# Low halves of the attention keys made by TensorE in PSUM instead of by VectorE

## The chip, the cores and the metric

The kernel runs on one core of a Trainium2 chip. The metric is the device time of one execution in microseconds (us), the median of several runs. A core has five engines that run side by side: TensorE (PE in the profile, its weight loads apart as PEld), VectorE (DVE), ScalarE (ACT), GpSimd (POOL) and SyncE (SP, which issues the DMAs here).

## The reference

Four images of 32 by 32 tokens with 64 channels pass a convolution and state-scan block (the Mamba-like layer), then plain attention of the layer-normed tokens with themselves, then a mixture of eight experts. Only the attention matters here:

```python
def _L1_attn_ref(x):
    attn = jnp.einsum('bnd,bmd->bnm', x / TEMPERATURE, x)
    attn = jax.nn.softmax(attn, axis=-1)
    return jnp.einsum('bnm,bmd->bnd', attn, x)
...
t = t + _L1_attn_ref(_ln_t(t))
t = t + _L1_ffn_ref(_ln_t(t), ...)
```

Queries, keys and values are one tensor, the normed tokens v (1024 tokens of 64 channels for each of the four images, called batches below).

## The kernel before, in words

Each engine has its own program, written out in order; semaphores tie them together. Batches are pipelined by hand: `step(b)` runs the attention and the experts of batch b while the scan of batch b+1 goes on beside it, in a loop of two steps and one more written out, with a tail for the last batch.

The scores need more than half precision, so each key is split in a high half (4096 times v, rounded to 16 bits) and a low half (what the rounding left). Two tiles of 128 rows hold them: `keys_hl` has the high halves in rows 0 to 63 and the low ones in rows 64 to 127, `keys_lh` the other way round. A score unit (`scores`, lines 727 and 728) is two 16-bit matmuls, `keys_hl` with `keys_hl` and with `keys_lh`.

The keys of a batch are made in one place of the program, four times in all:

1. VectorE ends the layer norm, writing v twice side by side into `v1` in float32 (line 1141).
2. TensorE turns `v1` into PSUM tile `pB`, eight transposes of 128 by 128 (`keys`, line 713), a semaphore (`t1_made`) after each four, that is for each half of the tokens.
3. For each half ScalarE rounds rows 0 to 63 into `keys_hl` (line 411) and rows 64 to 127 into `keys_lh` (line 413).
4. VectorE makes the two low halves, 4096 times `pB` minus the rounded rows (line 1151), four instructions in a batch.

On TensorE what follows `keys` in a step is `experts_tokens` of the batch before, twice (lines 796 and 800: the bias of the experts and the sums turned back by float32 matmuls with the identity as moving operand), then `b0_rows` (line 541, four records of 512 columns), then the four first score units. In the first of the four places, ahead of the loop, only `b0_rows` stands between `keys` and the scores; in the last there is no `b0_rows`. On VectorE `keys` is followed by `finished` (line 1213, it waits for each half of `experts_tokens`), then, where there is a batch to come, by `softplus` (line 1010), `scan_inputs` (line 1019, it needs `b0_rows`) and `forward_inputs`, which in its middle waits for TensorE's `count` (line 634, a small matmul behind the first score units; VectorE reads it on line 1032). ScalarE goes on to the exponentials of the scores (`weights`, line 420).

Of the kernel before, what the change touches and what calls it, by code (L numbers as in the profile page):

```python
# [10 lines left out]
F16 = mybir.dt.float16  # L11
I32 = mybir.dt.int32
ALU = mybir.AluOpType
ACT = mybir.ActivationFunctionType
AX = mybir.AxisListType

B, H, W, C = 4, 32, 32, 64
# [3 lines left out]
P = 128  # L21
J = L // P
# [8 lines left out]
KEY_SCALE = 4096.0  # L31


def hybrid_block(nc, x, w_in, conv_w, conv_b, w_xproj, w_dt, b_dt, A_log, D_param, ln_w, ln_b, w_out,
# [4 lines left out]
    with ExitStack() as ctx:  # L39
        def sb(name, shape, dt=F32):  # L40
            return ctx.enter_context(nc.sbuf_tensor(name, shape, dt))

        def pb(name, shape):
            return ctx.enter_context(nc.psum_tensor(name, shape, F32))

        def sem(name):
            return ctx.enter_context(nc.semaphore(name))
# [14 lines left out]
        ident = sb("ident", [P, P])  # L62
# [3 lines left out]
        rest = sb("rest", [NS, DI])  # L66
        eps_c = sb("eps_c", [P, 1])
        rank = sb("rank", [P, J, E])
        wconv_pair = sb("wconv_pair", [P, 3, DI])
        wconv_last = sb("wconv_last", [P, 3, DI])  # L70
        wxT = sb("wxT", [DTR, DI])
# [29 lines left out]
        def big(name):  # L101
# [37 lines left out]
        v1 = sb("v1", [P, J, 2 * C])  # L139

        keys_hl = sb("keys_hl", [P, L], F16)
        keys_lh = sb("keys_lh", [P, L], F16)
# [18 lines left out]
        pA, pB, pC, pD = (pb(n, [P, L]) for n in ("pA", "pB", "pC", "pD"))  # L161
# [14 lines left out]
            sc_made probs_ready att_made oT_ready o_made x3_vec n3_ready t2_made xT2_ready lg_made gate_vec gate_d  # L176
            gate_e gate_ready gateT_made gateT_ready xg_ready xgT_made xgT_ready sum_made yT_ready
            moe_made half_done x_done stored
            x_turned q_turned g_turned live_delta live_w live_bc live_decay live_vec live_clear live_sum norm_vec""".split()
        s = {n: sem(n) for n in names}  # L180
        x_loaded = [sem(f"x_loaded{b}") for b in range(B)]
        block = ctx.enter_context(nc.Block())
# [28 lines left out]
        def sums_of(hh):  # L211
            return pC[:, hh * HALF + 2 * P:hh * HALF + 4 * P]

        def half(hh):
            return slice(hh * HALF, hh * HALF + HALF)
# [74 lines left out]
        def _(act):  # L290
# [117 lines left out]
            def keys(b):  # L408
                for hh in range(2):
                    act.wait_ge(s["t1_made"], 2 * b + hh + 1)  # L410
                    act.activation(keys_hl[0:C, half(hh)], pB[0:C, half(hh)], ACT.Copy,
                                   scale=KEY_SCALE).then_inc(s["keys_high"], 1)
                    act.activation(keys_lh[C:P, half(hh)], pB[C:P, half(hh)], ACT.Copy,
                                   scale=KEY_SCALE).then_inc(s["keys_high"], 1)

            def weights(b, first, end):
                for u in range(first, end):
# [120 lines left out]
        def _(pe):  # L538
# [78 lines left out]
            def b0_rows(b):  # L617
                rows(pA, w_b0[:], of(xa, b)).then_inc(s["b0_made"], 1)

            def c0_rows(b):  # L620
                pe.wait_ge(s["db_ready"], b + 1)
                rows(pA, w_c0[:], of(xa, b)).then_inc(s["c0_made"], 1)
# [5 lines left out]
            def count(b, beside):  # L628
                pe.wait_ge(s["dead_ready"], b + 1)
                if beside:  # L630
                    pe.wait_ge(s["keys_low"], 4 * b)
                else:
                    pe.wait_ge(s["c_copied"], b + 1)
                pe.matmul(pB[:, 0:1], mean_d[:], dead[:], start=True, stop=True).then_inc(s["dead_counted"], 1)
# [73 lines left out]
            def keys(b):  # L708
                for j in range(J):
                    if j % (J // 2) == 0:  # L710
                        pe.wait_ge(s["v1_ready"], 2 * b + j // (J // 2) + 1)
                        pe.sem_inc(s["pe_seen"], 1)
                    last = pe.transpose(pB[:, j * P:j * P + P], v1[:, j, :], ident[:])  # L713
                    if j in (J // 2 - 1, J - 1):
                        last.then_inc(s["t1_made"], 1)

            def scores(b, units):
                for m, hh in units:
                    u = UNIT_ORDER.index((m, hh))
                    if u < 3:  # L720
                        pe.wait_ge(s["keys_low"], 4 * b + 2 + 2 * hh)
                    if u >= 2:
                        pe.wait_ge(s["probs_ready"], UNITS * b + u - 1)
                    own = keys_hl[:, m * P:m * P + P]
                    bank = pD[:, half(u % 2)]

                    pe.matmul(bank, own, keys_hl[:, half(hh)], start=True, stop=False)  # L727
                    pe.matmul(bank, own, keys_lh[:, half(hh)], start=False, stop=True).then_inc(s["sc_made"], 1)  # L728
# [63 lines left out]
            def experts_tokens(b, hh):  # L792
                pe.wait_ge(s["yT_ready"], 2 * b + hh + 1)
                pe.wait_ge(s["gateT_ready"], b + 1)
                pe.sem_inc(s["pe_seen"], 1)
                pe.matmul(sums_of(hh), gateT[:],
                          bias_blk[:, hh * J // 2:(hh + 1) * J // 2, :].rearrange("k (a i) c -> k i a c", a=2),
                          start=True, stop=False)
                for i in range(2):
                    last = pe.matmul(sums_of(hh)[:, i * P:i * P + P], yT[:, (hh * 2 + i) * P:(hh * 2 + i) * P + P],  # L800
                                     ident[:], start=False, stop=i == 1)
                last.then_inc(s["moe_made"], 1)
# [33 lines left out]
            projected_tokens(0)  # L836
            front_rest(B - 1)
            pe.wait_ge(s["front_read"], 4 * B)
            keys(0)
            pe.wait_ge(s["c_copied"], 2)  # L840
            b0_rows(1)

            def step(b, more):
                scores(b, UNIT_ORDER[0:4])
                for m in range(J):
                    if m == 1:
                        count(b + 1, True)
                    if m == 2:
                        c0_rows(b + 1)
                    if m == 3:  # L850
                        sum_rows(b + 1)
                    if m + 2 < J:
                        attended(b, m, m + 1)
                        scores(b, UNIT_ORDER[2 * m + 4:2 * m + 6])
                attended(b, J - 2, J)
                directions(b + 1, (0,))
                attended_tokens(b)
                directions(b + 1, (1,))
                if more:
                    pe.wait_ge(s["g_ready"], 4 * b + 8)  # L860
                    pe.sem_inc(s["pe_seen"], 1)
                    delta_rows(b + 2, pA)
                directions(b + 1, (2, 3))
                live_rows(b + 1, more)
                router_rows(b)
                logits(b)
                direct(b + 1)
                if more:
                    pe.wait_ge(s["pos_ready"], b + 3)
                variance(b + 1)  # L870
                gate_columns(b)
                turned(b, 0)
                turned(b, 1)
                if more:
                    next_bc_rows(b + 2)
                turned(b, 2)
                turned(b, 3)
                projected(b + 1)
                turned(b, 4)
                turned(b, 5)  # L880
                projected_tokens(b + 1)
                turned(b, 6)
                turned(b, 7)
                experts(b, 0)
                experts(b, 1)
                keys(b + 1)
                experts_tokens(b, 0)
                experts_tokens(b, 1)
                if more:
                    pe.wait_ge(s["c_copied"], b + 3)  # L890
                    b0_rows(b + 2)
# [27 lines left out]
        def _(dve):  # L919
            def on(name, at):  # L920

                def done(ins):
                    ins.then_inc(s[name], 1)
                    dve.wait_ge(s[name], at)
                return done
# [61 lines left out]
            dve.wait_ge(s["a_exped"], 1)  # L987
            on("a_ready", 1)(dve.tensor_scalar(a_neg[:], a_exp[:], -1.0, FMIN, ALU.mult, ALU.max))
            on("a_ready", 2)(dve.tensor_reduce(a_slow[:], a_neg[:, 1:NS], AX.X, ALU.max))
            dve.tensor_scalar(center[:], ident[:], -1.0 / DI, None, ALU.add).then_inc(s["d4_ready"], 1)  # L990
            dve.wait_ge(s["d4_ready"], 2)
            group_norm(1)
# [152 lines left out]

            def keys(b):
                for hh in range(2):
                    for k, (part, high, low) in enumerate(((slice(0, C), keys_hl, keys_lh),
                                                           (slice(C, P), keys_lh, keys_hl))):
                        dve.wait_ge(s["keys_high"], 4 * b + 2 * hh + k + 1)  # L1150
                        dve.scalar_tensor_tensor(low[part, half(hh)], pB[part, half(hh)], KEY_SCALE, high[part, half(hh)],
                                                 ALU.mult, ALU.subtract).then_inc(s["keys_low"], 1)

            def attended(b):

# [133 lines left out]
```

## Time and profile before

| | |
|---|---|
| median of three runs | 317.24 us (316.34 to 317.31) |
| the profiled execution | 316.02 us, of which 313.4 us is its span |
| mean granted clock of TensorE | 0.976 of full speed |
| TensorE busy | 270.9 us, 86% of the span |
| VectorE busy | 231.8 us, 74% |
| ScalarE busy | 186.3 us, 59% |
| GpSimd busy | 16.1 us, 5% |

Busy shares are means over the whole span. Matmuls are pipelined: the duration of one is the time from its start to its last result, and the distance between two starts is what it costs in a row of them. Of the span's 313.4 us the chain that ended last is TensorE for one half, VectorE and ScalarE for a fifth each.

### The profile page before, as it was taken

Reading aid. Unit: us, or ns where it says so; the run is one execution under the profiler, and the core shown is the slowest. Engines: PE = TensorE matmul, PEld = TensorE weight load, DVE = VectorE, ACT = ScalarE, POOL = GpSimd, SP = SyncE. Lnnn points to the kernel's source line nnn. Section 1 sums busy time; section 2 is a strip of 40 time slices with the busy share of each in tenths; the row PEclk is TensorE's granted clock in tenths of the full one; section 3 lists DMA queues with packets and bytes.
Section 4 is the critical chain, followed back from the end, with each engine's and each line's share of the span. In section 5 each row is a group of like instructions: output and inputs, shape, how many; then the busy total and the mean of one; then the engine's idle time right before and its main releaser. Section 6 shows DMA issues by size and latency. Waiting matters only on the chain.

```text
span 313.4 us, 3736 instructions
## 1 busy us (share of the span) xinstructions
PE 270.9 (86%) x1115; PEld 123.6 (39%) x1115; DVE 231.8 (74%) x502; ACT 186.3 (59%) x322; POOL 16.1 (5%) x18
## 2 busy tenths in 40 slices
PE   4598998797759999788999997889998779999896
PEld 3443433342233234436432363553223446323564
DVE  7564599961547998897989989798999977304571
ACT  1628982983297385886654868846384265562160
POOL 7000120000200000002000000110000000000000
PEclk9799999999979999999999999999999979999899
DMA  6200000000000000000000000000000000000000
GB/s 192 36 1 3 0 0 0 0 1 0 0 1 2 0 0 3 0 0 3 33 1 0 0 0 0 0 0 33 0 2 0 1 0 2 33 1 0 2 0 33
DMA packets 4343, 3.02 MB, mean 10 GB/s; under 512 B 2276, under 2 KB 3432, under 8 KB 4328
## 3 DMA queue, kind: packets, MB, share of 16 engines
q1 hardware_dynamic: 4328, 2.84, 3.1%
q8 instruction: 7, 0.11, 0.2%
q14 instruction: 8, 0.07, 0.1%
HBM read 1.79 MB, written 1.05 MB: 9 GB/s over the span
## 4 chain that ended last, share of the span: by engine, by line
PE 50%; DVE 22%; ACT 20%; issue 6%; DVEq 0%; POOL 0%; ACTq 0%; POOLq 0%
PE pA L541 7%; PE pC L737 7%; PE pC L588 5%; PE pB L668 4%; PE pD L727 4%; PE pD L728 3%; PE pB L697 3%; PE pD L772 2%; DVE ln_p L1126 2%; PE pC L762 2%; PE pC L596 2%; PE pB L713 2%; ACT db L346 2%; PE pB L541 2%; PE pC L800 2%
## 5 line engine op out<-in xcount | busy, mean ns | idle before, releaser
L420 ACT ACTIVATE probs<-pD 128x512 f32<-128x512 f32 x64 | 37.6, 593 | 35.7 <-PE pD L728 35.4
L737 PE MATMUL pC<-probs,v 128*64 128x512 f32 x128 | 34.5, 616 | 1.3 <-issue 0.6
L727 PE MATMUL pD<-keys_hl 128*128 128x512 f16 x64 | 24.6, 384 | 1.6 <-ACT probs L420 1.6
L728 PE MATMUL pD<-keys_lh,keys_hl 128*128 128x512 f16 x64 | 24.3, 379 | 0.0
L588 PE MATMUL pC<-xpad,wconv_pair 128*128 128x512 f32 x48 | 21.4, 596 | 0.8 <-DVE w_bc L985 0.7
L772 PE MATMUL pD<-ident,xpad 128*128 128x128 f32 x128 | 18.2, 284 | 2.6 <-issue 2.4
L1203 DVE TENSOR_TENSOR xpad<-xpad,gate 128x512 f32<-128x512 f32 x32 | 19.9, 685 | 0.1
L281 POOL TENSOR_TENSOR bcp_t<-hs 16x1024 f32<-16x1024 f32 x4 | 10.0, 2505 | 187.9 <-DVE x L1095 156.7
L443 ACT ACTIVATE probs<-pD 128x512 f32<-128x512 f32 x32 | 17.5, 593 | 2.6 <-PE pD L772 2.5
L772 PEld LDWEIGHTS pD<-ident,xpad 128*128 128x128 f32 x128 | 14.3, 144 | 11.9 <-issue 10.8
L727 PEld LDWEIGHTS pD<-keys_hl 128*128 128x128 f16 x64 | 6.2, 97 | 28.8 <-ACT probs L420 18.0
L668 PE MATMUL pB<-hs,center 128*128 128x512 f32 x32 | 15.3, 602 | 0.0
L788 PE MATMUL pC<-probs,expert 128*64 128x256 f32 x128 | 14.7, 382 | 0.0
L588 PEld LDWEIGHTS pC<-xpad,wconv_pair 128*128 128x128 f32 x48 | 8.9, 189 | 12.7 <-issue 11.3
L737 PEld LDWEIGHTS pC<-probs,v 128*64 128x64 f32 x128 | 6.6, 134 | 17.5 <-issue 17.4
L420 ACT ACTIVATION_READ_ACCUMULATOR probs<-pD 128x1 f32 x64 | 12.7, 198 | 0.0
L404 ACT ACTIVATE ln_l<-ln_v 128x8 f32<-128x8 f32 x8 | 1.7, 208 | 17.4 <-DVE ln_v L1132 17.4
L697 PE MATMUL pB<-q,wout 128*64 128x512 f32 x16 | 8.2, 1102 | 4.2 <-DVE q L1091 2.4
L541 PE MATMUL pA<-q,mean_d 128*128 128x512 f32 x16 | 7.8, 608 | 4.6 <-ACT q L388 4.6
L596 PE MATMUL pC<-xpad,wconv_last 64*128 64x512 f32 x48 | 11.4, 606 | 0.0
L1157 DVE TENSOR_REDUCE o_d<-o_s 128x8 f32<-128x16 f32 x4 | 0.7, 165 | 14.4 <-ACT probs L420 14.4
L713 PE MATMUL pB<-ident,v 128*128 128x128 f32 x32 | 5.6, 316 | 6.3 <-ACT zs L334 3.8
(218 smaller groups left out, 567.3 us busy)
## 6 DMA issues: line engine op xcount, KB each, us to landing
x_tok<-in_x_dram SPq DMA_DIRECT2D x4, 256.0 KB, 3.6
out_dram<-x SPq DMA_DIRECT2D x3, 256.0 KB, 2.0
out_dram<-x SPq DMA_DIRECT2D x2, 128.0 KB, 1.7
hs<-in_L_conv_conv_w_dram SPq DMA_DIRECT2D x2, 96.0 KB
hs<-in_L_conv_conv_w_dram SPq DMA_DIRECT2D x1, 192.0 KB
w_in<-in_L_conv_w_in_dram SPq DMA_DIRECT2D x2, 64.0 KB
expert<-in_L_ffn_expert_w_dram SPq DMA_DIRECT2D x2, 64.0 KB
bias_blk<-in_L_ffn_expert_b_dram SPq DMA_DIRECT2D x8, 2.0 KB
```

What stands on the lines that cost most here:

```text
L420: act.activation(probs[:, m, half(hh)], pD[:, half(u % 2)], ACT.Exp, scale=KEY_SCALE ** -2, accum_out=o_s[:, m, hh:hh + 1]).then_inc(s["pr ...
L443: act.activation(xgT[:, :, j * P:j * P + P], pD[:, half(j % 2)].rearrange("d (t p) -> d t p", p=P), ACT.Copy).then_inc(s["xgT_ready"], 1)
L541: last = pe.matmul(dst[:, half(hh)], lhsT, src[:, half(hh)], start=start, stop=stop)
L588: pe.matmul(pC[:, half(hh)], wconv_pair[:, dy, :], image_rows(slice(0, P), b, hh, dy, 0), start=dy == 0, stop=False)
L596: last = pe.matmul(pC[:, half(hh)], wconv_last[part[hh], dy, :], image_rows(part[hh], b, hh, dy, 2 - hh), start=False, stop=dy == 2)
L668: last = pe.matmul(pB[:, half(hh)], center[:], views[k][:, hh * H // 2:(hh + 1) * H // 2, :], start=first, stop=False)
L697: last = pe.matmul(pB[hh * C:hh * C + C, 0:HALF], wout[:], slots[:, hh * J // 2:(hh + 1) * J // 2, :], start=True, stop=True)
L727: pe.matmul(bank, own, keys_hl[:, half(hh)], start=True, stop=False)
L728: pe.matmul(bank, own, keys_lh[:, half(hh)], start=False, stop=True).then_inc(s["sc_made"], 1)
L737: last = pe.matmul(pC[hh * C:hh * C + C, 0:HALF], v1[:, m, 0:C], probs[:, m, half(hh)], start=m == 0, stop=m == J - 1)
L772: last = pe.transpose(pD[:, j % 2 * HALF + t * P:j % 2 * HALF + t * P + P], xg[j % (J // 2)][:, t * P:t * P + P], ident[:])
L1203: dve.tensor_tensor(xg[j % len(xg)].rearrange("p (e c) -> p e c", e=E), n3[:, j:j + 1, :].to_broadcast([P, E, C]), gate[:, j, :].unsqueeze ...
```

## The change

VectorE no longer makes the low halves. ScalarE first rounds all 128 rows of a half of `pB` into `keys_lh` in one instruction. TensorE then overwrites that half of `pB`: a 16-bit matmul of a new constant matrix `minus` (the identity times minus 1/4096) with the rounded rows, and four float32 matmuls of `v1` with the identity added on top, so that `pB` holds v minus its rounded value. ScalarE copies 4096 times that into the low rows of `keys_hl`, and, once VectorE has copied the high rows from `keys_lh` to `keys_hl`, into rows 0 to 63 of `keys_lh`. `low_parts` of the first half of the tokens stands behind `keys` on TensorE, that of the second half between the two `experts_tokens`; ahead of the loop both follow `keys`. `minus` is made once by VectorE during the setup. In the diff the first `keys` is ScalarE's, `low_parts` is TensorE's, and the last `keys` is VectorE's.

```diff
+        minus = sb("minus", [P, P], F16)
...
             def keys(b):
                 for hh in range(2):
                     act.wait_ge(s["t1_made"], 2 * b + hh + 1)
-                    act.activation(keys_hl[0:C, half(hh)], pB[0:C, half(hh)], ACT.Copy,
+                    act.activation(keys_lh[:, half(hh)], pB[:, half(hh)], ACT.Copy,
                                    scale=KEY_SCALE).then_inc(s["keys_high"], 1)
-                    act.activation(keys_lh[C:P, half(hh)], pB[C:P, half(hh)], ACT.Copy,
-                                   scale=KEY_SCALE).then_inc(s["keys_high"], 1)
+                for hh in range(2):
+                    act.wait_ge(s["lows_made"], 2 * b + hh + 1)
+                    act.activation(keys_hl[C:P, half(hh)], pB[C:P, half(hh)], ACT.Copy,
+                                   scale=KEY_SCALE).then_inc(s["keys_low"], 1)
+                    act.wait_ge(s["keys_copied"], 2 * b + hh + 1)
+                    act.activation(keys_lh[0:C, half(hh)], pB[0:C, half(hh)], ACT.Copy,
+                                   scale=KEY_SCALE).then_inc(s["keys_low"], 1)
...
+            def low_parts(b, hh):
+                pe.wait_ge(s["keys_high"], 2 * b + hh + 1)
+                pe.sem_inc(s["pe_seen"], 1)
+                pe.matmul(pB[:, half(hh)], minus[:], keys_lh[:, half(hh)], start=True, stop=False)
+                for j in range(hh * J // 2, (hh + 1) * J // 2):
+                    last = pe.matmul(pB[:, j * P:j * P + P], v1[:, j, :], ident[:], start=False,
+                                     stop=j % (J // 2) == J // 2 - 1)
+                last.then_inc(s["lows_made"], 1)
...
             pe.wait_ge(s["front_read"], 4 * B)
+            pe.wait_ge(s["minus_made"], 1)
             keys(0)
+            low_parts(0, 0)
+            low_parts(0, 1)
...
                 keys(b + 1)
+                low_parts(b + 1, 0)
                 experts_tokens(b, 0)
+                low_parts(b + 1, 1)
                 experts_tokens(b, 1)
...
+            dve.tensor_scalar(minus[:], ident[:], -1.0 / KEY_SCALE, None, ALU.mult).then_inc(s["minus_made"], 1)
             dve.tensor_scalar(center[:], ident[:], -1.0 / DI, None, ALU.add).then_inc(s["d4_ready"], 1)
...
             def keys(b):
                 for hh in range(2):
-                    for k, (part, high, low) in enumerate(((slice(0, C), keys_hl, keys_lh),
-                                                           (slice(C, P), keys_lh, keys_hl))):
-                        dve.wait_ge(s["keys_high"], 4 * b + 2 * hh + k + 1)
-                        dve.scalar_tensor_tensor(low[part, half(hh)], pB[part, half(hh)], KEY_SCALE, high[part, half(hh)],
-                                                 ALU.mult, ALU.subtract).then_inc(s["keys_low"], 1)
+                    dve.wait_ge(s["keys_high"], 2 * b + hh + 1)
+                    dve.tensor_copy(keys_hl[0:C, half(hh)], keys_lh[0:C, half(hh)]).then_inc(s["keys_copied"], 1)
```

## Rows read from the trace of the kernel before

**Rows 1.** The page: its first line, and the chain that ended last by engine.

```profile
span 313.4 us, 3736 instructions
...
PE 50%; DVE 22%; ACT 20%; issue 6%; DVEq 0%; POOL 0%; ACTq 0%; POOLq 0%
```

**Rows 2.** The chain, 145 to 175 us: start, us on the chain, what.

```profile
147.95 0.14 issue
148.09 1.23 PE pB L713 x8
149.32 0.63 PE pC L796 x2
...
151.85 1.72 PE pA L541 x4
...
158.31 0.12 PE pB L634 x2
```

**Rows 3.** Timeline, 145 to 158 us: start, duration, instruction, [idle before, its end].

```profile
148.75 0.59 ACT L411 ACTIVATE keys_hl<-pB 64x512 f16<-64x512 f32 x1 [1.27 <-PE pB L713]
...
149.05 0.27 PE L713 MATMUL pB<-ident,v 128*128 128x128 f32 x1
...
149.25 0.70 PE L796 MATMUL pC<-bias_blk,gateT 64*128 64x256 f32 x2
...
149.81 0.68 DVE L1151 SCALAR_TENSOR_TENSOR keys_lh<-pB,keys_hl 64x512 f16<-64x512 f32 x1
...
151.97 0.69 DVE L1151 SCALAR_TENSOR_TENSOR keys_hl<-pB,keys_lh 64x512 f16<-64x512 f32 x1
...
152.69 0.75 DVE L1213 TENSOR_TENSOR x<-x,pC 128x256 f32<-128x256 f32 x2
...
154.04 0.60 ACT L420 ACTIVATE probs<-pD 128x512 f32<-128x512 f32 x1 [2.85 <-PE pD L728]
```

**Rows 4.** Timeline of TensorE: four L800 matmuls, then two of a score unit.

```profile
149.88 0.71 PE L800 MATMUL pC<-ident,xpad 128*128 128x128 f32 x4
...
150.09 0.50 PE L800 MATMUL pC<-ident,xpad 128*128 128x128 f32 x3
...
150.20 0.39 PE L800 MATMUL pC<-ident,xpad 128*128 128x128 f32 x2
...
150.31 0.28 PE L800 MATMUL pC<-ident,xpad 128*128 128x128 f32 x1
...
153.41 0.38 PE L727 MATMUL pD<-keys_hl 128*128 128x512 f16 x1
...
153.63 0.38 PE L728 MATMUL pD<-keys_lh,keys_hl 128*128 128x512 f16 x1
```

**Rows 5.** Timeline of the first of the four places, 88 to 99 us.

```profile
91.57 0.59 ACT L411 ACTIVATE keys_hl<-pB 64x512 f16<-64x512 f32 x1
...
92.13 2.50 PE L541 MATMUL pA<-xa,w_b 128*128 128x512 f32 x4
...
94.47 0.38 PE L727 MATMUL pD<-keys_hl 128*128 128x512 f16 x1
```

**Rows 6.** Busy time by windows: window, us, engines, granted TensorE clock, DMA share, GB/s.

```profile
92.00:93.00 1.00, 1.00 (x4) 0.48 (x3) 0.36 (x1) 0.95 (x3) 0.00 (x0) 0.50 0.00 0
93.00:94.00 1.00, 1.00 (x3) 0.52 (x2) 0.97 (x2) 0.97 (x2) 0.00 (x0) 0.82 0.03 8
```

**Rows 7.** Timeline of the last place: the first score unit.

```profile
267.68 0.38 PE L727 MATMUL pD<-keys_hl 128*128 128x512 f16 x1
```

**Rows 8.** Line 1032: what VectorE's idle time before it waited for, us and times.

```profile
  PE pB L634: 3.4, 3
```

**Rows 9.** Timeline of the setup, 12 to 31 us.

```profile
24.59 0.15 DVE L955 TENSOR_TENSOR gdev<-gmv,pB 64x3 f32<-64x3 f32 x1 [3.87 <-PE pB L557]
```

**Rows 10.** Groups by form, VectorE and ScalarE: busy us, mean ns | idle before.

```profile
L990 DVE TENSOR_SCALAR center<-ident 128x128 f32<-128x128 f32 x1 | 0.2, 226 | 0.0
...
L420 ACT ACTIVATE probs<-pD 128x512 f32<-128x512 f32 x64 | 37.6, 593 | 35.7 <-PE pD L728 35.4
```

More of the change, by code:

```diff
@@ L178, in hybrid_block @@
             moe_made half_done x_done stored
-            x_turned q_turned g_turned live_delta live_w live_bc live_decay live_vec live_clear live_sum norm_vec""".split()
+            x_turned q_turned g_turned live_delta live_w live_bc live_decay live_vec live_clear live_sum norm_vec
+            minus_made lows_made keys_copied""".split()
         s = {n: sem(n) for n in names}
```

## The prediction

> **What bounds the kernel now.** I read the page first, for the span and for the chain that ended last [rows 1]: TensorE carries half of it, VectorE and ScalarE a fifth each, so what a stretch is worth has to be read in the stretch. Then I read the chain around the second of the four places in which keys are made [rows 2]. The reader is to see there that TensorE holds the chain without a break: the eight turns of `keys` from 148.09 us, the first piece of `experts_tokens` at 149.32, `b0_rows` at 151.85 for 1.72 us, the scores behind it, and `count` at 158.31. The timeline of the same stretch [rows 3] shows who stands beside it. VectorE makes low halves from 149.81 to 152.66 (151.97 + 0.69), but the first exponential at 154.04 names TensorE's matmul and not the lows as what it waited for, 2.85 us long. The third place repeats the second. In the last place [rows 7] and in the first [rows 5] the score units also start right behind the work that is ahead of them on TensorE.
>
> Last I looked for slack behind the place. VectorE's work there runs into line 1032, which reads `count`; in three places VectorE stood idle before it until TensorE had made it, 3.4 us together [rows 8]. So the scan behind it starts when TensorE lets it. TensorE's stretch from `keys` to `count` sets the time in places one to three, and in the last the tail of attention and experts hangs on the scores alone.
>
> **What is taken from VectorE.** Four low halves a batch, 2.85 us at the second place [rows 3], give way to two copies of 64x512 in 16 bits. No such copy is in the trace. From below I bound it by 0.23 us, a 128x128 float32 instruction of VectorE [rows 10]; from above by 0.68 us, the instruction that it replaces [rows 3]. I take 0.25 us. VectorE so gets 1.5 to 2.4 us less in each place. On the clock this is worth nothing: its next instruction, `finished`, waits for the second half of `experts_tokens`, which now stands behind both `low_parts`. It ended at 152.69 + 0.75 = 153.44 before [rows 3]; the second `experts_tokens` will end near 154.5 (below) and `finished` near 154.9; `softplus` and then `scan_inputs` come 1.5 us later, still ahead of `count`, which I expect 2.6 us later. VectorE's idle time before line 1032 therefore grows by about 1 us. The store that SP issues behind `finished` goes out as much later, with a whole step until `x4` is written again. GpSimd's product waits only for the norm ahead of `keys` and does not move.
>
> **What is added to ScalarE.** Six copies in place of four, 2 × 0.59 us more a batch: a copy of 128 rows costs what one of 64 costs, as an exponential over 128x512 takes 593 ns [rows 10] and a copy of 64x512 0.59 us [rows 3]. They lie in the 2.85 us for which ScalarE waits anyway [rows 3]; how near the last one comes to the scores follows below.
>
> **What is added to TensorE.** For each half one 16-bit matmul of 512 columns and four float32 matmuls of 128 columns. The 16-bit one costs what a score unit's first matmul costs in a row, 153.63 - 153.41 = 0.215 us [rows 4]. The float32 ones have the operands of line 800, whose matmul leaves two records; eight records a half, then. The starts of four such records are 149.88, 150.09, 150.20 and 150.31 [rows 4]: 0.21, 0.11, 0.11. The first distance has a weight load bare in it, the others hide theirs. Behind the 16-bit matmul the first load is covered by 0.215 us of streaming, so I take 0.111 for all eight: 0.89 us. A half is 1.10 us, and 0.1 us for the change to the weights of line 796 (149.25 against a last turn that starts at 149.05 and streams for the same 0.11 [rows 3]) or to the next matrix: 1.2 us.
>
> The first half also waits for ScalarE. Its copy starts at 148.75 and ends at 149.34 [rows 3]; TensorE answered VectorE's norm with 0.14 us of issue [rows 2], and I take the same here, so the first matmul starts at 149.48. It frees the engine at 149.48 + 0.215 + 0.89 + 0.1 = 150.68, where line 796 started at 149.25 [rows 3]: 1.43 us later. The second half's rows are long rounded: 1.2 us more. So 2.63 us in the second place, and as much in the third and the last, whose rows repeat these.
>
> What is queued behind the new wait on TensorE is `experts_tokens`, and VectorE's `finished` waits for that; both are counted above. One `experts_tokens` takes 1.27 us, from 149.25 to 0.2 us behind the start of its last record at 150.31 [rows 3, 4]; so the first will run from 150.68 to 151.95, the second half's matmuls to 153.15 and the second `experts_tokens` to 154.4. The last ScalarE copy: the second half's matmuls start near 151.95, their last result comes at 151.95 + 0.215 + 0.78 + 0.28 = 153.2, two copies end at 154.4, and the scores start at 153.41 + 2.63 = 156.0. A margin of 1.6 us. In the last place there is no `b0_rows` in between: the scores start at 267.68 + 2.63 = 270.3 and the last copy ends near 270.4, but only the third unit reads the second half, and it waits for an exponential anyway.
>
> In the first place TensorE runs at half clock until about 93.4 us (0.50 granted in the window from 92, 0.82 in the next [rows 6]). ScalarE's copy ends at 92.16 [rows 5], the first matmul starts at 92.30 and streams 0.43 us at 1.2 GHz; three records at 0.22 bring 93.4, five at 0.11 bring 93.94, the second half with 0.1 between takes it to 95.15, and four records of `b0_rows` at full clock, 1.72 us [rows 2], to 96.87, where the scores started at 94.47 [rows 5]: 2.4 us. `b0_rows`, which paid the slow clock before (2.50 us [rows 5]), no longer does; the loss only changes hands.
>
> `minus` costs VectorE 0.23 us as the like instruction of line 990 does [rows 10], ahead of a norm in which VectorE waits 3.87 us for TensorE [rows 9]: nothing. Were that cover gone it would cost its 0.23 us once.
>
> **Sum.** 2.4 + 3 × 2.63 = 10.3 us. On the profiled execution, whose own time is 316.02 us, this gives 326.3; that execution is 1.2 us below the median of the runs shown, so on 317.24 it gives 327.5 us.
>
> **A rule against the change.** The Trainium skill, "TensorE: Matmul & The Clock Gate", Part 3, The mechanism, says that a weight load overlaps running matmuls only where its row group differs; all loads here use the full 128 rows. By it each of the eight records would cost matmul and load, and the sum would be that of the fourth rival below. Two of the three distances in [rows 4] speak against it.
>
> **The rivals.**
>
> 1. The turns cost more. If each float32 matmul carried a bare load in one of its two records, eight records cost 4 × (0.21 + 0.11) = 1.28 us, a half 1.5 with its 16-bit matmul, and the four places 2.9 + 3 × 3.2 = 12.6 us: 329.8 on the median. For it: the one 0.21 in three. Against it: the pair behind it shows none.
> 2. The turns cost less. `keys` turns the same `v1` in eight records for eight turns, 1.23 us with a wait in its middle [rows 2]. If the second turning left one record each, a half is 0.215 + 0.44 + 0.1 = 0.75 us, the places 1.5 + 3 × 1.73 = 6.7 us: 323.9. Against it: line 800's two records a matmul.
> 3. ScalarE's copies end last. If TensorE came to the scores before them, each late pair would cost up to 1.2 us a place: 4.8 more at most, 332.3. It decides from the point at which the copies end later than the scores could start; the margin is 1.6 us in the second place.
> 4. Every load is bare: eight records at 0.21, a half 2.0 us, the places 4.0 + 3 × 4.3 = 16.9 us: 334.1.
> 5. TensorE's delay runs into slack. If VectorE's scan, and not `count`, set the middle of the steps, only the last place would cost its 2.63 us, or little more: near 320, and with the relief of VectorE set against it no change. Against it: the idle time before line 1032 [rows 8].
> 6. Faster: VectorE is what sets the end of the places. Then its relief counts, up to 4 × 2.4 = 9.6 us, 307.6. It would need VectorE to reach line 1032 behind `count` and `finished` not to wait for the delayed `experts_tokens`; [rows 8] say that the first is not so, the order of work on TensorE that the second is not.
>
> **How the numbers follow.** The forecast has 0.70; the rivals 0.10, 0.08, 0.03, 0.03, 0.03 and 0.03. Less than 0.3%, 1 us, is about what a measurement of this kernel can't tell from no change. All cases but the last and a part of the fifth are slower: faster 0.03, same 0.03, slower 0.94. The range goes from the cheap turns, 324.0, to a little over the dear ones, 330.5; the third, the fourth and the last two cases are left out. The predicted time is the forecast's 327.5.
>
> **What would show it.** In the profile after, line 541 of `b0_rows` and the first score unit should start 2.4 us later in the first place and 2.6 us later, from the start of `keys`, in each of the others; the new float32 records should stand 0.11 us apart, two to a matmul; the 16-bit matmul should start 0.14 us behind ScalarE's copy. The exponentials should still name TensorE, not ScalarE's copies, and VectorE should idle longer before lines 1213 and 1032. The prediction is wrong if the records stand further apart or are half as many, if the scores wait for `keys_low`, or if a step grows by clearly less than its place does, which would mean slack that I did not see.

## The result and the profile after

The changed kernel takes 327.89 us, the median of four runs (327.53 to 330.21), against 317.27 us for the kernel before in the same comparison (four runs, 316.34 to 321.63). The ratio is 1.036, with a 95% interval of 1.032 to 1.040: slower, by 10.6 us on the medians, where 10.3 were forecast. Ratios leave out runs more than 1.5% above the fastest of their kernel, such as the one of 321.63 us here.

The profiled execution of the changed kernel took 328.18 us, 12.2 more than that of before; the span grew by 13.1, the time outside the span fell by 0.9. Line numbers move by the lines that were put in: `keys` turns at L720, `low_parts` has its 16-bit matmul at L727 and its float32 turns at L729, the first piece of `experts_tokens` is L812, `b0_rows` L548, the scores L743 and L744, ScalarE's copies L413, L417 and L420, VectorE's copy L1171, `finished` L1232, and the line that reads `count` (L641) is L1054.

The page's first line, its busy times by engine and the chain by engine, to be held against [rows 1]:

```profile
span 326.5 us, 3884 instructions
...
PE 283.0 (87%) x1187; PEld 132.9 (41%) x1187; DVE 223.3 (68%) x495; ACT 191.4 (59%) x330; POOL 16.1 (5%) x18
...
PE 52%; DVE 23%; ACT 17%; issue 6%; DVEq 0%; POOL 0%; ACTq 0%; POOLq 0%
```

TensorE has a larger share of a longer chain. The second place, timeline from 153 to 162 us (start, duration, instruction, idle time before it and what ended it), answers to [rows 3, 4]:

```profile
153.34 1.23 PE L720 MATMUL pB<-ident,v 128*128 128x128 f32 x8 [1.05 <-DVE v L1163]
154.00 1.20 ACT L413 ACTIVATE keys_lh<-pB 128x512 f16<-128x512 f32 x2 [1.28 <-PE pB L720]
154.74 0.38 PE L727 MATMUL pB<-keys_lh,minus 128*128 128x512 f16 x1 [0.18 <-ACT keys_lh L413]
...
155.05 0.49 DVE L1171 COPY keys_hl<-keys_lh 64x512 f16<-64x512 f16 x2
155.94 0.70 PE L812 MATMUL pC<-bias_blk,gateT 64*128 64x256 f32 x2
...
157.11 0.38 PE L727 MATMUL pB<-keys_lh,minus 128*128 128x512 f16 x1
...
158.31 0.70 PE L812 MATMUL pC<-bias_blk,gateT 64*128 64x256 f32 x2
159.03 0.59 ACT L420 ACTIVATE keys_lh<-pB 64x512 f16<-64x512 f32 x1
...
159.69 0.42 DVE L1232 TENSOR_TENSOR x<-x,pC 128x256 f32<-128x256 f32 x1 [1.88 <-PE pC L816]
...
161.21 0.38 PE L743 MATMUL pD<-keys_hl 128*128 128x512 f16 x1
...
161.84 0.60 ACT L427 ACTIVATE probs<-pD 128x512 f32<-128x512 f32 x1 [2.21 <-PE pD L744]
```

The chain of the same stretch (start, us on the chain, what) answers to [rows 2]:

```profile
154.60 0.14 issue
154.74 0.38 PE pB L727
155.12 0.89 PE pB L729 x8
...
157.28 0.21 PE pB L727
157.49 0.89 PE pB L729 x8
```

From the start of `keys` to the first score is 161.21 - 153.34 = 7.87 us, where before it was 153.41 - 148.09 = 5.32 [rows 2, 4]: the place costs 2.55. The eight float32 records of a half take 0.89 us on the chain, the answer to ScalarE's copy 0.14 us of issue. The exponential still names TensorE's matmul, and the last ScalarE copy ends at 159.62, 1.6 us ahead of the scores. The granted clock is 1.00 through the second place in every profile of which it is read here.

Each of the four places read in the same way, with the starts of its `keys` and of its first score in both traces (the four `keys` of before start at 90.40, 148.09, 207.04 and 264.07, the scores at 94.47, 153.41, 212.36 and 267.68):

```
place     keys later by   first score later by   the place costs
first         0.41              2.93                 2.52
second        5.25              7.80                 2.55
third         7.82             10.37                 2.55
last         10.56             13.10                 2.54
```

The four add up to 10.16 us. Between the places nothing is given back: the steps grow by what their places grow, but for one stretch of 2.3 us ahead of the second place (2.93 to 5.25). That stretch is in the windows, here two of after, then their like of before (window, length, busy time by engine, granted TensorE clock):

```profile
132.00:134.00 2.00, 2.00 (x3) 0.33 (x1) 1.76 (x11) 0.87 (x2) 0.00 (x0) 0.50 0.00 0
134.00:136.00 2.00, 0.79 (x2) 0.42 (x2) 1.93 (x10) 1.55 (x2) 0.00 (x0) 0.50 0.00 0
```

```profile
129.00:131.00 2.00, 1.26 (x3) 0.19 (x1) 1.76 (x10) 1.04 (x3) 0.00 (x0) 1.00 0.00 0
131.00:133.00 2.00, 1.09 (x3) 0.65 (x4) 1.93 (x10) 1.97 (x3) 0.00 (x0) 1.00 0.00 0
```

TensorE runs there at 0.50, that is 1.2 GHz, until past 138 us, and at 2.4 GHz in the profile of before. The four matmuls of L548 at 131.23 took 3.18 us, the same four 1.98 before. The change has no instruction in that stretch, so whether it caused the fall had to be tried (last experiment).

VectorE waits, us in total, times and longest, after:

```profile
DVE x L1232 <- PE pC L816: 18.2, 8, 6.2
...
DVE all_dead L1054 <- PE pB L641: 6.5, 3, 2.4
```

`finished` waits 18.2 us for `experts_tokens`, in eight waits, where it was 7.0 in two before. The wait ahead of the line that reads `count` went from 3.4 us [rows 8] to 6.5, by 0.8 in the first place and 1.1 in each of the next two: what VectorE was relieved of is idle time.

### The profile page after: what moved, and what is told of

Its sections match the earlier page's. It is cut to its first block, busy times and chain, and to the rows that moved or that the text cites. A ratio compares the mean times of both kernels' runs of the same rounds, so it can differ in the third digit from the quotient of the medians.

```text
span 326.5 us, 3884 instructions
## 1 busy us (share of the span) xinstructions
PE 283.0 (87%) x1187; PEld 132.9 (41%) x1187; DVE 223.3 (68%) x495; ACT 191.4 (59%) x330; POOL 16.1 (5%) x18
## 3 DMA queue, kind: packets, MB, share of 16 engines
HBM read 1.79 MB, written 1.05 MB: 9 GB/s over the span
## 4 chain that ended last, share of the span: by engine, by line
PE 52%; DVE 23%; ACT 17%; issue 6%; DVEq 0%; POOL 0%; ACTq 0%; POOLq 0%
PE pA L548 8%; PE pC L753 7%; PE pC L595 5%; PE pB L675 4%; PE pD L743 4%; PE pB L548 3%; PE pD L744 3%; PE pB L704 3%; PE pB L729 2%; PE pD L788 2%; DVE ln_p L1148 2%; PE pC L778 2%; PE pC L603 2%; ACT db L348 2%; PE pC L816 2%
## 5 line engine op out<-in xcount | busy, mean ns | idle before, releaser
L743 PE MATMUL pD<-keys_hl 128*128 128x512 f16 x64 | 24.6, 384 | 1.6 <-ACT probs L427 1.6
L744 PE MATMUL pD<-keys_lh,keys_hl 128*128 128x512 f16 x64 | 24.3, 379 | 0.0
L743 PEld LDWEIGHTS pD<-keys_hl 128*128 128x128 f16 x64 | 6.2, 97 | 28.7 <-ACT probs L427 18.0
L1232 DVE TENSOR_TENSOR x<-x,pC 128x256 f32<-128x256 f32 x8 | 3.4, 422 | 18.2 <-PE pC L816 18.2
L548 PE MATMUL pA<-q,mean_d 128*128 128x512 f32 x16 | 9.3, 712 | 4.2 <-ACT q L390 4.2
L720 PE MATMUL pB<-ident,v 128*128 128x128 f32 x32 | 5.6, 313 | 6.3 <-ACT zs L336 3.8
```

What stands on the lines that cost most here:

```text
L548: last = pe.matmul(dst[:, half(hh)], lhsT, src[:, half(hh)], start=start, stop=stop)
```

## The experiments

**The kernel after, again.** No edit; it tells what belongs to the kernel and what to one execution.

> The changed kernel once more, unedited. Theory (TensorE's stretch at the four places sets the time, 2.5 us in each, 10.2 us in all): about 327.5 us; the scores of the four batches come 2.5, 5.1, 7.6 and 10.2 us later than before, apart from what the clock does elsewhere. In the profile after, TensorE ran at half clock from about 132 to 139 us, which it did not before, and lost some 2.3 us there. If that fall belongs to the change, it is there again at the same place, and the median stays near 328; if it is a matter of the single execution, it is absent or elsewhere.

Measured: ratio 1.030 (1.024 to 1.036), median 327.4 us against 316.45. In this profile the stretch at 132 us is at full clock, and the first place isn't:

```profile
92.00:94.00 2.00, 2.00 (x10) 1.67 (x9) 0.57 (x2) 0.72 (x2) 0.00 (x0) 0.50 0.00 0
94.00:96.00 2.00, 2.00 (x10) 1.85 (x10) 0.00 (x0) 1.18 (x2) 0.00 (x0) 0.50 0.04 8
...
132.00:134.00 2.00, 2.00 (x5) 0.69 (x5) 1.62 (x8) 1.44 (x1) 0.00 (x0) 1.00 0.00 0
```

The first place then costs 3.8 us instead of 2.5. The other three cost 2.55 each again. Behind the third place another half clock, from 253.6 us, costs 1.2. So the 2.55 belongs to the kernel; the places of the half clock do not.

**Without the second turn.** Only the 16-bit matmul of each half is left; the lows are then minus the rounded rows alone.

```diff
-                pe.matmul(pB[:, half(hh)], minus[:], keys_lh[:, half(hh)], start=True, stop=False)
-                for j in range(hh * J // 2, (hh + 1) * J // 2):
-                    last = pe.matmul(pB[:, j * P:j * P + P], v1[:, j, :], ident[:], start=False,
-                                     stop=j % (J // 2) == J // 2 - 1)
+                last = pe.matmul(pB[:, half(hh)], minus[:], keys_lh[:, half(hh)], start=True, stop=True)
```

> The changed kernel without the four float32 matmuls of each half, so that the low halves are minus the high ones (part of the computation left out). Theory (eight records of 0.111 us a half, all on the path): 8 x 0.89 = 7.1 us less than the changed kernel, 320.8 us. If each record carried its weight load bare (0.21 us): 13.4 us less, 314.5. If VectorE or the handshakes between the engines set the places, and not TensorE's streaming: under 2 us less, above 326.

Measured: ratio 1.015 (1.006 to 1.024), median 322.91 us against 316.45, where 320.8 was expected. The runs lie between 320.93 and 326.51 us, with mean granted clocks from 0.973 down to 0.953. The second place says more than they do:

```profile
152.54 1.23 PE L720 MATMUL pB<-ident,v 128*128 128x128 f32 x8 [1.05 <-DVE v L1160]
...
158.63 0.38 PE L740 MATMUL pD<-keys_hl 128*128 128x512 f16 x1
```

158.63 - 152.54 = 6.09 us, 1.78 less than the 7.87 with the second turn: 16 records at 0.111. The other 0.77 of the place's 2.55 are the wait, the two 16-bit matmuls and a change of weights. Rivals 1, 2 and 4 of the prediction (dear turns, cheap turns, bare loads) fall here.

**Matmuls with no purpose.** The kernel before, with eight float32 128x128 matmuls put ahead of `b0_rows` in each place, 16 records as the change has, and nothing else of it: no wait, no copies, VectorE's subtractions kept.

```diff
+            def dummy():
+                for i in range(8):
+                    pe.matmul(pA[:, i % 4 * P:i % 4 * P + P], ident[:], ident[:], start=True, stop=True)
...
                     pe.wait_ge(s["c_copied"], b + 3)
+                dummy()
+                if more:
                     b0_rows(b + 2)
```

> The kernel before, with eight float32 matmuls of the identity with itself into an unused half of PSUM on TensorE in each of the four places, ahead of b0_rows (in the last place ahead of the scores); nothing else changes and nothing reads them. They are the eight matmuls of the second turn without the 16-bit ones, the handshakes and ScalarE's copies. Theory (TensorE's time in the places is all on the path, 16 records of 0.111 us): 4 x 1.8 = 7.1 to 7.5 us more than before, 323.8 where before is 316.5. If there is slack behind the places that takes some of it: clearly less, under 4 us.

Measured: ratio 1.032 (1.029 to 1.034), median 325.95 us against 316.66. In the second place:

```profile
152.62 1.23 PE L713 MATMUL pB<-ident,v 128*128 128x128 f32 x8 [1.05 <-DVE v L1148]
...
156.22 1.95 PE L719 MATMUL pA<-ident 128*128 128x128 f32 x16
158.01 1.88 PE L541 MATMUL pA<-xa,w_b 128*128 x4
159.73 0.38 PE L731 MATMUL pD<-keys_hl 128*128 128x512 f16 x1
```

The place takes 7.11 us against 5.32, 1.79 more, with 158.01 - 156.22 = 1.79 for the 16 records. The last two places cost the same 1.79, the first 1.98, 7.3 in all. Work on TensorE alone passes through to the end in full, with VectorE's load unchanged: TensorE sets the time of the places, which rivals 5 and 6 denied. The medians moved by 9.3, 2 us more than the places and than was expected. In the profile the surplus is again a half clock, from 132 to 139 us, worth 2.0.

**VectorE's relief alone.** The kernel before, with each of its four subtractions replaced by a cheaper instruction that makes the low half zero.

```diff
-                        dve.scalar_tensor_tensor(low[part, half(hh)], pB[part, half(hh)], KEY_SCALE, high[part, half(hh)],
-                                                 ALU.mult, ALU.subtract).then_inc(s["keys_low"], 1)
+                        dve.tensor_scalar(low[part, half(hh)], high[part, half(hh)], 0.0, None,
+                                          ALU.mult).then_inc(s["keys_low"], 1)
```

> The kernel before, with VectorE's four subtractions a batch replaced by four 16-bit multiplications of the high half by zero from SBUF to SBUF (the low halves are zero, part of the computation left out); no other engine changes. Theory (VectorE's time in the places is worth nothing): the same as before, 317.3 within 1 us, though VectorE has some 1.6 us less to do in each place. Rival (VectorE's relief counts on the clock): 4 x 1.6 = 6.4 us less, 310.9.

Measured: ratio 1.000 (0.996 to 1.005), median 316.62 us against 316.45. The second place:

```profile
150.63 0.30 PE L713 MATMUL pB<-ident,v 128*128 128x128 f32 x1 [1.05 <-DVE v L1141]
...
152.36 0.28 DVE L1151 TENSOR_SCALAR keys_lh<-keys_hl 64x512 f16<-64x512 f16 x1
...
155.96 0.38 PE L727 MATMUL pD<-keys_hl 128*128 128x512 f16 x1
```

And VectorE's idle time ahead of line 1032, in us and times:

```profile
  PE pB L634: 5.8, 3
```

The instruction fell from 0.68 us to 0.28, the place took 5.33 us against 5.32, and the idle time went from 3.4 us [rows 8] to 5.8. What VectorE is spared buys nothing in the kernel before. The experiment takes 4 × 0.40 = 1.6 us a place off VectorE, the change some 2.2: four subtractions of 0.69 less two copies of 0.28. Rival 6 is out.

**The second turnings behind both `experts_tokens`.** The kernel after, with the order changed so that the copies have long ended when TensorE asks for them.

```diff
                 keys(b + 1)
-                low_parts(b + 1, 0)
                 experts_tokens(b, 0)
-                low_parts(b + 1, 1)
                 experts_tokens(b, 1)
+                low_parts(b + 1, 0)
+                low_parts(b + 1, 1)
```

> The changed kernel with both low_parts behind both experts_tokens in the steps, so that VectorE's finished is no longer held up by them; TensorE's work is the same. Theory (only TensorE's work counts): the wait of some 0.3 us for ScalarE's first copy goes in three places, and in the last place the scores wait 0.2 us for ScalarE's copies: 0.7 us less than the changed kernel, 327.2, within 1 us of it. Rival (what costs the time is the delay of VectorE's chain behind finished): 1.5 to 2.4 us less in each of two places, about 324.

Measured: ratio 1.034 (1.028 to 1.041), median 327.91 us: no gain that can be measured. Second place, then the first score of the last:

```profile
151.55 0.30 PE L720 MATMUL pB<-ident,v 128*128 128x128 f32 x1 [1.05 <-DVE v L1163]
...
159.08 0.38 PE L743 MATMUL pD<-keys_hl 128*128 128x512 f16 x1
...
279.44 0.39 PE L743 MATMUL pD<-keys_hl 128*128 128x512 f16 x1 [0.19 <-ACT keys_lh L420]
```

The second place takes 7.53 us, 0.34 less: the answer to ScalarE and the extra changes of weights are gone, the matmuls stay. In the last place the scores now wait for ScalarE's copy, `keys_lh` of L420, 0.19 us, and the place takes 6.17 us (`keys` started at 273.27) where after took 6.15. The exponentials there also wait until ScalarE has made its second pair of copies, and from the first score to the end it takes 46.11 us instead of 45.70. So most of the 0.34 won in each of two places is lost in the last: this is rival 3 made to happen. Most of the change's cost is matmuls, and this order doesn't take it away.

**`b0_rows` off the place, before and after.** If the loss is TensorE's work between `keys` and the scores, other work taken out of that stretch should bring some of it back. The same move was made in both kernels, for the second and the third place; in the kernel before it is this:

```diff
                 projected_tokens(b + 1)
+                if more:
+                    pe.wait_ge(s["c_copied"], b + 3)
+                    b0_rows(b + 2)
                 turned(b, 6)
...
                 experts_tokens(b, 1)
-                if more:
-                    pe.wait_ge(s["c_copied"], b + 3)
-                    b0_rows(b + 2)
```

> The kernel before, with b0_rows of the steps moved from behind experts_tokens to behind projected_tokens, so that its 1.72 us fill the time for which TensorE waits for VectorE's norm ahead of keys (1.04 us at the second place and as much at the third). Theory (the stretch from keys to the scores is TensorE's own work without a break, and only the idle time ahead of it can hide anything): 1.0 us less in each of two places, 2.0 us less, 314.5 where before is 316.5. If VectorE's low halves stand behind the scores' start, the scores then wait for them and nothing is gained.

> The changed kernel with the same move of b0_rows. Theory: 1.0 us less in each of two places than the changed kernel, 325.4 where that is 327.4; but b0_rows no longer stands between the second low_parts and the scores, so the scores may now wait for ScalarE's copies: they end some 1.5 us behind the last matmul of low_parts, and experts_tokens covers 1.27 us of it. Then a little less is gained, 326.

Measured: in the kernel before, ratio 1.000 (0.997 to 1.003), median 316.31 us against 316.66; in the kernel after, 1.025 (1.023 to 1.027), median 324.53. The move is worth some 3 us after and nothing measurable before. Three rows of the kernel before with the move, the scores of the first three places, say how far it got:

```profile
95.26 0.38 PE L727 MATMUL pD<-keys_hl 128*128 128x512 f16 x1
...
152.89 0.38 PE L727 MATMUL pD<-keys_hl 128*128 128x512 f16 x1
...
210.54 0.38 PE L727 MATMUL pD<-keys_hl 128*128 128x512 f16 x1
```

VectorE's idle time ahead of line 1032 in it, and a window of its last step:

```profile
  PE pB L634: 1.8, 1
```

```profile
246.00:248.00 2.00, 1.49 (x2) 0.00 (x0) 1.86 (x12) 0.69 (x2) 0.00 (x0) 0.50 0.00 0
```

From score to score the first step takes 57.63 us and the second 57.65, where before took 58.94 and 58.95: 1.3 us a step, not the 1.72 that `b0_rows` lasts, as TensorE had not that much idle time ahead of `keys` (1.04 us behind the last result of the work before it), and has none there now. VectorE's idle time ahead of line 1032 is used up too: it waits for `count` once, 1.8 us in the first place, instead of three times (3.4 us [rows 8]). Of the 2.6 us 0.8 was lost up to the first score (95.26 against 94.47). The last step took 2.1 us more than before; in it the clock was at half from 244.6 to 248.0 us, and VectorE reached `count` 0.7 us later behind the scores. One profile doesn't tell apart what each of the two cost. In the kernel after, two rows of the second place, from a fixed matmul ahead of the moved work (line 697 before, 704 after) to the first score:

```profile
142.16 2.03 PE L704 MATMUL pB<-q,wout 128*64 128x512 f32 x4 [1.03 <-DVE q L1113]
...
157.96 0.38 PE L743 MATMUL pD<-keys_hl 128*128 128x512 f16 x1
```

The same stretch in the four kernels:

```
kernel              L697 or L704   first score   between
before                 138.98         153.41       14.43
before, moved          139.77         152.89       13.12
after                  144.21         161.21       17.00
after, moved           142.16         157.96       15.80
```

The move is worth 1.3 us there before and 1.2 after, and the change costs 2.57 without it and 2.68 with it: moving `b0_rows` buys back nothing of the change itself. VectorE still has some idle time ahead of `count` in the kernel after (0.35 us in the second place). Why the medians moved by 3 us in one kernel and not in the other isn't shown; it lies outside these stretches. My expectation for the kernel before, 2 us faster, missed; for the kernel after 325.4 us was expected.

**And in the first place too.** Both kernels again, with `keys(0)` and `b0_rows(1)` also ahead of the wait for `front_read` (in the kernel after, the two `low_parts` behind it).

```diff
-            pe.wait_ge(s["front_read"], 4 * B)
             keys(0)
             pe.wait_ge(s["c_copied"], 2)
             b0_rows(1)
+            pe.wait_ge(s["front_read"], 4 * B)
```

> The kernel before with b0_rows early in the steps and in the first place too: there keys and b0_rows stand ahead of the wait for ScalarE's reads of the front, in the 3.8 us for which TensorE waits and after which its clock falls. Theory: 1.0 us less in the second place and up to 1.0 in the third, where VectorE is only 1 us behind TensorE; in the first place the low halves, which come from ScalarE and VectorE, end last, so 0.4 to 0.9 us less there. About 2 to 2.5 us less, 314.3 where before is 316.6, if clock falls elsewhere don't blur it.

> The changed kernel with the same moves. Theory: of the 2.5 us and more in the first place some 0.6 is left, since keys and b0_rows lie in TensorE's waiting time and the scores stand behind ScalarE's first pair of copies; 1.3 us each in the second and the third, 2.5 in the last: 5.7 us more than before, 322.3 where before is 316.6. It stays slower than before, as TensorE still has some 2.2 us more work in each place.

Measured: in the kernel before, ratio 1.000 (0.996 to 1.003), median 316.95 us against 317.14; in the kernel after, 1.016 (1.011 to 1.022), median 323.22. The first missed; the second came 0.9 above its 322.3. The first place of the kernel after, from its timeline, then a row and two windows of the kernel before, show why:

```profile
88.63 1.28 PE L720 MATMUL pB<-ident,v 128*128 128x128 f32 x8 [1.66 <-issue]
89.74 1.88 PE L548 MATMUL pA<-xa,w_b 128*128 128x512 f32 x4
92.64 0.38 PE L727 MATMUL pB<-keys_lh,minus 128*128 128x512 f16 x1 [1.02 <-issue]
...
95.21 0.39 PE L743 MATMUL pD<-keys_hl 128*128 128x512 f16 x1 [0.19 <-ACT keys_lh L420]
```

```profile
93.09 0.61 PE L727 MATMUL pD<-keys_hl 128*128 128x512 f16 x1 [2.87 <-DVE keys_hl L1151]
```

```profile
90.00:92.00 2.00, 0.23 (x1) 0.00 (x0) 0.37 (x1) 1.94 (x4) 0.00 (x0) 1.00 0.00 0
...
94.00:96.00 2.00, 2.00 (x6) 0.33 (x5) 1.94 (x3) 1.40 (x5) 0.00 (x0) 0.50 0.00 0
```

In the kernel before TensorE had nothing left to do for 2.87 us ahead of the scores, and what ended that wait was VectorE's low half. By this row a relief of VectorE would count in the first place with this order of work, which wasn't tried by itself; that it buys nothing is shown for the order of the kernel before. TensorE then ran at half clock from 92.3 to about 99 us, and from 129.9 to 136.7. The first score came 1.4 us earlier than in the kernel before without the move and the second step was 1.3 shorter, but the first step was 2.8 longer and the last 2.1. In the kernel after the two turnings fill more than half of such idle time: 1.02 and 0.19 us of it are left. From `keys` to the first score the place takes 95.21 - 88.63 = 6.58 us, against 93.09 - 87.28 = 5.81 in the kernel before with the same move, 0.77 more instead of 2.52. Here most of the change's cost in that place lies in idle time. No version beat the kernel before by an amount that can be told from none.

**The kernel before, again.**

> The kernel before once more, for its profile: how long TensorE runs at half clock in the first place and where else its clock falls. Theory: the falls lie differently from execution to execution; about 316.5 us, more where more stretches at half clock fall into TensorE's work.

Measured: 318.1 us, 2.1 more than its first profile. Its windows of the first place:

```profile
92.00:94.00 2.00, 2.00 (x5) 0.97 (x4) 1.34 (x2) 1.92 (x4) 0.00 (x0) 0.50 0.01 4
94.00:96.00 2.00, 2.00 (x5) 0.57 (x4) 1.63 (x4) 0.00 (x0) 0.00 (x0) 0.54 0.00 0
```

The half clock lasted here until about 95.8 us, where it had ended near 93.4 in the first profile [rows 6], and the scores stood 1.1 us later. A second fall near 130 us cost 0.9. Both stretches that are slow in profiles of the changed kernel are thus slow in executions of the unchanged one too.

## Why the prediction was right, and where it was off

**TensorE's stretch sets the places.** Right. Sixteen records of matmuls with no purpose cost their 1.79 us in each of three places and 1.98 in the first; less work for VectorE cost and gained nothing in the order of the kernel before.

**The float32 records, 0.111 us apart, eight a half.** Right: 0.89 us on the chain, 1.78 us in a place by the experiment without them. The rule of the Trainium skill ("TensorE: Matmul & The Clock Gate", Part 3, The mechanism) by which loads of the same row group would not overlap does not fit these rows: with all 128 rows in use, eight loads and eight records took 0.89 us, not the 1.7 of rival 4. The same section of the Trainium skill also lets a load run ahead that goes to a background weight buffer; which buffer a load used no run here shows.

**The first half, 1.43 us later.** Right: `experts_tokens` started 155.94 - 153.34 = 2.60 us behind `keys` where it had been 149.25 - 148.09 = 1.16 [rows 2, 3], so 1.44, with 0.14 us of issue behind the copy as taken.

**The second half, 1.2 us.** Off: 1.10. From one `experts_tokens` to the next it is 158.31 - 155.94 = 2.37 us, against 1.27 before. The step that failed is "0.1 us for the change to the weights of line 796 or to the next matrix": the half itself does take 1.20 (157.11 to 158.31), but the `experts_tokens` ahead of it now takes 157.11 - 155.94 = 1.17 instead of 1.27, since the 16-bit matmul follows without the 0.1 that the next L796 had paid there. With both `low_parts` in a row, in the order tried, the first half measures 156.25 - 155.15 = 1.10 too. The term was counted twice, 0.1 us in three places.

**The first place, 2.4 us.** It measured 2.52 in the profiled execution, and 3.8 in the next one. What the prediction took from [rows 6], a half clock that ends at 93.4, holds for one execution; it can last until 96.5. In the profile after it ended at 94.3, and `keys` started 0.41 us later. That the prediction assumed one course of the clock is the weakest of its steps.

**The sum, 10.3 us.** The places measured 10.16. The prediction's agreement with the medians (10.3 against 10.6) is closer than its grounds, and in that part luck: the profiled execution was 12.2 us slower, and the surplus of 2.3 at 132 us, 0.4 in the setup and 0.2 in the last step, less 0.9 outside the span, was in no term of the sum. The stretch at 132 us was not foreseen, and it is not the change's own: it was absent from another execution of the changed kernel, and a like one stands in other kernels, that with the relief of VectorE alone among them. Two prices of rivals don't follow from their own terms: at 0.39 us more a half the dear turns would cost 13.4 us and not 12.6, 330.7 us and so just past the range that was to take them in, and at 0.79 more a half the bare loads 16.6 and not 16.9. Neither bears on the forecast.

**The hidden costs.** VectorE's copy took 0.28 us, not 0.25, and stays hidden. (The Trainium skill, "VectorE: DVE Perf Modes", section on the TRN2 errata, gives a measured fixed term of about 150 cycles beside the elements over the speed-up: 150 + 512 / 4 = 278 cycles at 0.96 GHz, an estimate of 0.29 us. The trace agrees, with a mean of 284 ns over eight copies.) `finished` ends at 160.11, or 154.86 on the clock of before (5.25 earlier): 154.9 was forecast. The last ScalarE copy leaves 1.6 us in the second place, as forecast. `minus` took 227 ns (0.23 forecast) in the setup; the start of the first `keys`, 0.41 later, holds whatever it costs. VectorE's idle time ahead of the reading of `count` grew by 0.8 to 1.1 us a place, where about 1 was forecast. What the prediction didn't ask is how much idle time VectorE has left there in the kernel before: 0.94 and 0.96 us in the second and the third place, which moving `b0_rows` used up. It had no part in the loss.

**What stays open.** Whether more work on TensorE brings falls of the clock more often. Idle matmuls worth 7.3 us in the places moved the medians by 9.3, the change, worth 10.2, by 10.6 and 11.0. One or two profiles a kernel can't settle that. Nor is it shown why moving `b0_rows` out of the places left the median of the kernel before where it was. A way without a second turning, minus the rounded rows added to the turned `v` that already stands in PSUM, wasn't tried.

## What to carry to other kernels

Work moved from an engine that waits to the one that sets the stretch cost its full length there and gained nothing on the other. Where another order left TensorE idle in the first place, most of the same work was hidden. Read first what ends the idle time of the engine to be relieved, and multiply the new instructions by the spacing of their like in a row, not by the duration of one (0.28 us shown, 0.11 spent). And when one profile of before and one of after are set side by side, split the difference at fixed instructions, so that a stretch of half clock in one of them isn't taken for the change.

## What the runs showed of the hardware

The clock of one kernel on one core falls in different stretches from one execution to the next. What TensorE did just ahead of it does not tell the two executions below apart, of the kernel after and of the kernel before: in the 2 us up to the fall at 132 us it was busy for the whole 2.00, and for the whole 2.00 in the like window of before, behind which the clock stayed full.

```profile
130.00:132.00 2.00, 2.00 (x14) 1.72 (x14) 1.16 (x4) 2.00 (x2) 0.00 (x0) 0.97 0.00 0
```

```profile
127.00:129.00 2.00, 2.00 (x15) 1.74 (x15) 1.28 (x5) 2.00 (x2) 0.00 (x0) 1.00 0.00 0
```

In the profiles above a fall cost 0.9 us (near 130 us, in the kernel before) to 2.3 us (at 132 us, in the kernel after) where TensorE is on the chain. The 16-bit copy of 64x512 within SBUF took 0.28 us on VectorE, the subtraction of the same shape that read float32 from PSUM 0.68.
